# A ViT tower on one core: the routed layer asks for the weights of slots 1 to 3 after the first rows, and PE gets dummy products around the lists

## The chip, the cores and the metric

The kernel runs on one core of one Trainium2 chip. The metric is the device time of one execution in microseconds (us), lower is better.

## What is computed

A small vision tower on 16 images of 36 tokens with 192 channels (576 tokens), everything in fp32: patch embedding, attention, a soft mixture of 64 experts, a selective-scan layer, and last a routed layer with 8 experts, of which each token takes two. Only this last layer matters here:

```python
h = h + _L1_ffn_ref(_layernorm(h, axis=-1), ...)

def _L1_ffn_ref(hidden_states, ln_gamma, ln_beta, router_w, w1, w2):
    x = _layernorm(hidden_states, ln_gamma, ln_beta)
    tokens = x.reshape(-1, D)
    probs = softmax(tokens @ router_w)
    topw, topi = jax.lax.top_k(probs, 2)
    gates = ...                                  # the two weights, normalised, 0 elsewhere
    h = silu(einsum('td,edf->etf', tokens, w1))  # 192 -> 768, per expert
    y = einsum('etf,efd->etd', h, w2)            # 768 -> 192
    return residual + einsum('te,etd->td', gates, y)
```

## The kernel before, in words

The five engines run programs of their own, written by hand in source order and tied by semaphores (`wait_ge`, `then_inc`). SP issues nearly all plain DMAs; an SP instruction that waits holds back every DMA behind it. POOL issues the indirect DMAs (gather and scatter of rows).

The routed layer sorts the 1152 token-expert pairs into 16 slots of 128 rows (`NSLOT`), each slot of one expert. Around the change it goes like this.

- **The lists.** DVE finds each token's two experts (L992 to L1010). PE counts them with two products (L1393, L1395; semaphore `ranked`). DVE works out each pair's slot and place and writes ten tiles `at_lo` (L1033), then which expert each slot has (L1034 to L1036, `slots_known`). PE multiplies `at_hi` and `at_lo` ten times as they come (L1398); the result, copied by DVE (L1038) and transposed by PE (L1401), gives the row numbers to gather (`take`, L1040) and to scatter (`give`, L1042).
- **The weights.** SP waits for `slots_known` (L366). `load_weights` (L357) reads a slot's expert from memory into a register and issues two DMAs: the up weights (L360, 96 x 1536 floats) and the down weights (L361, 128 x 1152 floats), 0.59 MB each. There are `NB` = 4 buffers, `f1s` and `f2s`. The first four slots' weights are asked for in one go (L367 to L369). In the loop behind, the up weights of slot s + 4 wait for slot s's up product (`up_done`), its down weights for slot s's down product (`down_done`).
- **The rows.** POOL gathers a slot's 128 rows (98 KB) from DRAM into `slx` (L492), four ahead; then in turn it gathers for slot s + 4 once its buffer has been transposed (`slx_turned`), and scatters slot s's result (L497).
- **PE per slot.** `turn_slot` transposes the rows (L1408, waits for `slx_loaded` of that buffer), `up` makes 768 hidden values (L1418, 12 products in 24 records, waits for `f1_loaded` and for DVE's copy `slT_ready`), `down` makes the output (L1430, waits for `f2_loaded` and ACT's SiLU). In `slot_steps` the transposes are two slots ahead and the up product one slot ahead of the down product:

```python
for stage, ahead in ((turn_slot, 2), (up, 1)):
    if not (last and b + ahead >= NB):
        stage(r + (b + ahead) // NB, (b + ahead) % NB, slot + ahead)
down(r, b, slot)
```

`keep_clock(n, bank)` (L1092) issues n products of 128 x 512 whose result nobody reads. Before the change it is called elsewhere in the program only.

A matmul in fp32 shows as two records in the profile, so ten products at L1398 are 20 records.

Of the kernel before, what the change touches and what calls it, by code (L numbers as in the profile page):

```python
# [70 lines left out]
def build_tower(nc, patches, w_patch, consts, half_w, rows, cols, b1t, b2n, scan_w, w1q, w2q, f1, f2, out):  # L71
# [8 lines left out]
    with ctx:  # L80
# [3 lines left out]
        def sem(name):  # L84
            return ctx.enter_context(nc.semaphore(name))
# [151 lines left out]
        slx_loaded = [sem(f"slx_loaded{s}") for s in range(NB)]  # L237
# [48 lines left out]
        def slot_inputs(half, n):  # L286

            c, p0, m, _, e = XS_PARTS[n]
            bs = slice(half * HALF, (half + 1) * HALF)
            if c == 1:  # L290
                src = ps[XS_BANKS[half][1]][p0:p0 + m, 0:4 * NE].rearrange("p (b a) -> p b a", b=HALF)
            else:
                src = ps[XS_BANKS[half][0]][:, e:8 * NE:2].rearrange("p (b a) -> p b a", b=HALF)
            return XS[p0:p0 + m, :, c, e, bs].rearrange("p a b -> p b a"), src
# [5 lines left out]
        def _(sp_):  # L300
# [56 lines left out]
            def load_weights(b, slot):  # L357

                e = sp_.value_load(slot_expert[0:1, ds(slot, 1)], min_val=0, max_val=NX - 1)
                yield sp_.dma_start(f1s[b][0:H], f1[ds(e, 1), :, :, :].rearrange("a p k n -> (a p) k n")).then_inc(f1_loaded[b], 16)  # L360
                yield sp_.dma_start(f2s[b], f2[ds(e, 1), :, :, :].rearrange("a p k n -> (a p) k n")).then_inc(f2_loaded[b], 16)  # L361
# [3 lines left out]
                sp_.dma_start(rows_in[TP * k:TP * (k + 1), :].rearrange("(t p) d -> p t d", t=TT), tk).then_inc(tokens_stored, 16)  # L365
            sp_.wait_ge(slots_known, 1)  # L366
            for b in range(NB):  # L367
                for _ in load_weights(b, b):
                    pass  # L369
            with sp_.Fori(0, NSLOT // NB - 1) as r:  # L370
# [718 lines left out]
        def _(pe):  # L1089
            mm, tr = nc.tensor.matmul, nc.tensor.transpose  # L1090

            def keep_clock(n, bank):  # L1092


                for _ in range(n):
                    mm(ps[bank][:, :], ones[:, :], hw[:, 0, 0:512], start=True, stop=True)
# [296 lines left out]
            mm(ps[6][:, 0:NE6], tri, seg[:, 1:NE6 + 1], start=True, stop=False)  # L1393
            pe.wait_ge(chosen, 2)
            mm(ps[6][:, 0:NE6], one_tile, before, start=False, stop=True).then_inc(ranked, 1)  # L1395
            for j in range(TOPK * TT):
                pe.wait_ge(lo_ready, j + 1)
                ins = mm(ps[7][0:NSLOT, 0:128], at_hi[:, j, :], at_lo[:, j, :], start=(j == 0), stop=(j == TOPK * TT - 1))  # L1398
            ins.then_inc(list_step, 1)
            pe.wait_ge(list_step, 2)  # L1400
            tr(ps[0][:, 0:NSLOT], held, ident[0:NSLOT, 0:NSLOT]).then_inc(list_step, 1)  # L1401

            def turn_slot(r, b, slot):
                pe.wait_ge(slx_loaded[b], 16 * r + 16)
                if not (isinstance(slot, int) and slot < 2):
                    pe.wait_ge(slT_ready, slot - 1)
                for k in range(2):
                    ins = tr(ps[b % 2][0:H, k * 128:(k + 1) * 128], slx[b][:, k * H:(k + 1) * H], ident)  # L1408
                ins.then_inc(slx_turned, 1)
# [130 lines left out]
```

## Time and profile before

| | us |
|---|---|
| median of 3 runs | 513.07 (512.02 to 513.07) |
| the profiled execution | 512.82 |
| its span in the profile | 511.0 |
| routed layer in that span, from the last product of the layer before to the end | about 388 to 511 |

The profile is that of one execution. Its times count from the start of the span. PEclk is the clock granted to TensorE as a share of full speed: 1.00 is 2.4 GHz and 0.50 is 1.2 GHz. The DMA share is how busy the core's 16 DMA engines were on average in a stretch. "SPq" stands for SP's issue of a DMA. Of a DMA the time to landing counts from its issue to the increment of its semaphore.

### The profile page before, as it was taken

The numbers are of one execution on the slowest core, as the hardware profiler recorded it, in microseconds if no ns is written. First come the engines' busy times: TensorE is split into PE (matmuls) and PEld (weight loads), VectorE is DVE, ScalarE is ACT, GpSimd is POOL, SyncE is SP. The second block draws the span as 40 slices with busy tenths as digits, with TensorE's granted clock in tenths as the row PEclk, the third lists the DMA queues.
The fourth block names the chain that finished last, engine by engine and source line by source line (L and its number), as shares of the span: only waits on it lengthen the run. The fifth ranks groups of instructions, "written<-read, shape, count | busy, mean of one in ns | idle before, by whom it ended". The sixth has DMA issues, their size and how long they took to land.

```text
span 511.0 us, 7591 instructions
## 1 busy us (share of the span) xinstructions
PE 359.4 (70%) x2839; PEld 265.1 (52%) x2839; DVE 225.2 (44%) x562; ACT 117.7 (23%) x264; POOL 94.7 (19%) x140
## 2 busy tenths in 40 slices
PE   6868993086776657566663796877697449999990
PEld 5746782053454433223232454544476349999990
DVE  2365667985111100100021948899997532122113
ACT  1023431023111100101010047655712101221210
POOL 4004422702000000003300200000014122343320
PEclk9979998577998997858786898999899659999996
DMA  8999400001999999999992000000000497999913
GB/s 328 439 422 433 195 2 2 0 0 27 409 421 437 419 437 424 423 437 427 427 351 50 17 18 1 0 1 1 1 0 1 143 300 207 285 268 264 281 44 119
DMA packets 19479, 108.07 MB, mean 211 GB/s; under 512 B 3580, under 2 KB 10492, under 8 KB 15228
## 3 DMA queue, kind: packets, MB, share of 16 engines
q1 hardware_dynamic: 16812, 103.89, 53.9%
q0 software_dynamic: 1536, 3.15, 2.2%
q10 hardware_dynamic: 1104, 0.67, 0.4%
q8 instruction: 17, 0.28, 0.2%
q14 instruction: 10, 0.08, 0.0%
HBM read 103.47 MB, written 3.78 MB: 210 GB/s over the span
## 4 chain that ended last, share of the span: by engine, by line
PE 44%; DMA 20%; DVE 20%; issue 6%; ACT 6%; SPq 3%; POOL 1%; DVEq 0%; POOLq 0%; ACTq 0%
DMA ring<-in_w1q_dram 7%; PE ps L1418 7%; DMA ys_dram<-ar 6%; DVE ring L942 5%; DMA ring<-rows_in,ring 5%; PE ps L1257 4%; PE ps L1243 4%; PE ps L1430 4%; PE ps L1110 3%; PE ps L1287 2%; DVE ring L935 2%; PE ps L1132 2%; SPq L318 2%; PE ps L1151 2%; DVE ar L720 2%
## 5 line engine op out<-in xcount | busy, mean ns | idle before, releaser
L1257 PE MATMUL ps<-ring,ar 128*32 128x192 f32 x768 | 45.6, 400 | 25.7 <-ACT ar L580 15.1
L1243 PE MATMUL ps<-ring,ar 128*32 128x384 f32 x384 | 40.4, 559 | 15.3 <-DMA ring<-in_w1q_dram 13.5
L1257 PEld LDWEIGHTS ps<-ring,ar 128*32 128x32 f32 x768 | 31.8, 132 | 36.3 <-DMA ring<-in_w2q_dram 15.1
L1418 PE MATMUL ps<-ring 128*128 128x128 f32 x384 | 48.0, 284 | 0.0
L1418 PEld LDWEIGHTS ps<-ring 128*128 128x128 f32 x384 | 46.7, 201 | 0.0
L871 DVE TENSOR_TENSOR ar<-ps,b 128x384 f32<-128x384 f32 x16 | 8.9, 558 | 64.6 <-PE ps L1247 64.6
L1349 PE MATMUL ps<-ring,cst 128*128 128x288 f32 x96 | 27.7, 436 | 12.9 <-DVE ring L948 12.9
L1430 PE MATMUL ps<-ring 128*128 128x192 f32 x192 | 33.7, 326 | 0.0
L876 DVE COPY ar<-ps 128x192 f32<-128x192 f32 x16 | 5.7, 357 | 61.6 <-PE ps L1257 61.6
L1058 DVE COPY ring<-ps 128x192 f32<-128x192 f32 x16 | 5.7, 357 | 59.5 <-PE ps L1430 59.5
L942 DVE TENSOR_TENSOR_SCAN ring<-ring 128x1152 f32<-128x1152 f32 x12 | 30.6, 2552 | 2.4 <-ACT ring L643 2.4
L1243 PEld LDWEIGHTS ps<-ring,ar 128*32 128x32 f32 x384 | 14.0, 121 | 33.9 <-issue 33.7
L578 ACT ACTIVATE ar<-ps 128x384 f32<-128x384 f32 x16 | 7.9, 491 | 102.8 <-PE ps L1243 102.8
L1430 PEld LDWEIGHTS ps<-ring 128*128 128x128 f32 x192 | 30.9, 190 | 0.0
L1349 PEld LDWEIGHTS ps<-ring,cst 128*128 128x128 f32 x96 | 18.5, 201 | 21.6 <-DVE ring L948 17.0
L667 ACT ACTIVATE ring<-ps 128x512 f32<-128x512 f32 x16 | 9.6, 597 | 76.5 <-PE ps L1418 76.5
L497 POOL DMA_INDIRECT rows_out<-ring x16 | 15.8, 987 | 53.3 <-DVE ring L1058 53.3
L454 POOL COPY ar<-ar 128x192 f32 x14 | 4.9, 348 | 109.2 <-PE ps L1243 109.2
L1322 PE MATMUL ps<-ring 128*128 128x288 f32 x64 | 20.9, 450 | 6.1 <-ACT ring L624 6.0
L1119 PE MATMUL ps<-cst,ar 72*96 72x72 f32 x48 | 5.7, 266 | 27.5 <-DVE ar L720 22.1
L430 POOL TENSOR_TENSOR ar<-ar,cst 96x432 f32<-96x432 f32 x16 | 14.2, 907 | 52.1 <-DVE ar L778 34.8
L523 ACT ACTIVATE ar<-ps 96x144 f32<-96x144 f32 x24 | 5.7, 286 | 76.3 <-PE ps L1119 76.3
(237 smaller groups left out, 622.0 us busy)
## 6 DMA issues: line engine op xcount, KB each, us to landing
ring<-in_w1q_dram SPq DMA_DIRECT2D x16, 2304.0 KB, 29.3
ring<-in_w2q_dram SPq DMA_DIRECT2D x16, 2304.0 KB, 31.8
ring<-in_f_dram SPq DMA_DIRECT2D x32, 576.0 KB, 7.5
ring<-in_patches_dram SPq DMA_DIRECT2D x3, 576.0 KB, 6.1
ring<-in_scan_w_dram SPq DMA_DIRECT2D x1, 1531.5 KB, 22.8
ys_dram<-ar SPq DMA_DIRECT2D x64, 12.0 KB, 26.2
rows_in<-ring SPq DMA_DIRECT2D x2, 480.0 KB, 3.5
hw<-in_half_w_dram SPq DMA_DIRECT2D x1, 840.0 KB, 9.1
```

The lines of the kernel that those rows point to most:

```text
L318: sp_.dma_start(ys_dram[ds(QUAD * quad + q, 1), :, :].rearrange("a b d -> (a b) d"), ysb[p0:p0 + B, s, :]).then_inc(ys_stored[s], 16)
L430: ins = nc.gpsimd.tensor_tensor(kbd[0:H, g, :, :], kT[:, g:g + 1, PAIR * t:PAIR * (t + 1)].to_broadcast([H, 6, PAIR]), cst[0:H, C_HEAD:C_H ...
L497: gp.indirect_dma_start(out=rows_out, out_offset=bass.IndirectOffsetOnAxis(ap=give[:, slot:slot + 1], axis=0), in_=sly[slot % NB], in_offs ...
L720: yield V.tensor_scalar(dst[:, t, :], x[t], mv[0:p, t0 + t, 0:1], rs[3][0:p, t0 + t:t0 + t + 1], SUB, MULT)
L942: V.tensor_tensor_scan(hst[k % 2], dA[k % 2], dBu[k % 2], 0.0, MULT, ADD).then_inc(scan_done, 1)
L1110: ins = mm(ps[t][0:PAIR, 0:D], pat[:, k, PAIR * t:PAIR * (t + 1)], wpa[:, k, :], start=(k == 0), stop=(k == KP - 1))
L1243: ins = mm(ps[s % 2][32 * j:32 * j + 32, 0:NFT * 128], XSq[s % 2][:, a, c, :], w1s[s][:, a, c, fh * NFT * 128:(fh + 1) * NFT * 128], start ...
L1257: ins = mm(ps[4 + s % 2][32 * q:32 * q + 32, 0:D], hg[:, t, g0:g0 + 2, :].rearrange("p g b -> p (g b)"), w2s[s][:, q, fh * NFT + t, :], st ...
L1322: mm(ps[6 + n % 2][:, 0:TH], sel[n], xd, start=True, stop=True).then_inc(bc_done, 1)
L1349: ins = mm(ps[3 + c][:, 0:TH], ident, hC[(k - 1) % 2][:, j * TH:(j + 1) * TH], start=(g == 0 and j == 0), stop=(g == NS // NG - 1 and j == ...
L1418: ins = mm(ps[bank + 2 * (b % 2)][:, c * 128:(c + 1) * 128], f1s[b][:, k, f * 128:(f + 1) * 128], slT[b % 2][:, k, :], start=(k == 0), sto ...
L1430: ins = mm(ps[6 + b % 2][:, 0:D], gT[b % 2][:, f, :], f2s[b][:, f, :], start=(f == 0), stop=(f == KF - 1))
```

## The change

SP now waits, between the weights of slot 0 and those of slot 1, until the gathered rows of slots 0 and 1 have landed. PE gets two dummy products between the counting and the list product, and four after the list's transpose, all into bank 4 (`keep_clock(2, 4)`, `keep_clock(4, 4)`).

```diff
@@ -365,6 +365,9 @@
             sp_.wait_ge(slots_known, 1)
             for b in range(NB):
+                if b == 1:
+                    sp_.wait_ge(slx_loaded[0], 16)
+                    sp_.wait_ge(slx_loaded[1], 16)
                 for _ in load_weights(b, b):
                     pass
@@ -1393,12 +1396,14 @@
             mm(ps[6][:, 0:NE6], one_tile, before, start=False, stop=True).then_inc(ranked, 1)
+            keep_clock(2, 4)
             for j in range(TOPK * TT):
                 pe.wait_ge(lo_ready, j + 1)
                 ins = mm(ps[7][0:NSLOT, 0:128], at_hi[:, j, :], at_lo[:, j, :], start=(j == 0), stop=(j == TOPK * TT - 1))
             ins.then_inc(list_step, 1)
             pe.wait_ge(list_step, 2)
             tr(ps[0][:, 0:NSLOT], held, ident[0:NSLOT, 0:NSLOT]).then_inc(list_step, 1)
+            keep_clock(4, 4)
```

PE's own order around the lists, before; the names in brackets are the semaphores that the instruction waits for:

```order
L1393 MATMUL ps<-ring 128x48 [waits chosen]
L1395 MATMUL ps<-ring 128x48 [waits chosen]
L1398 MATMUL ps<-ring 16x128 [waits lo_ready] x10
L1401 MATMUL ps<-cst,ring 128x16 [waits list_step]
L1408 MATMUL ps<-cst,ring 96x128 [waits slx_loaded0,routed_padded,lists_ready]
```

and with the change, where every line number is 3 to 5 higher:

```order
L1396 MATMUL ps<-ring 128x48 [waits chosen]
L1398 MATMUL ps<-ring 128x48 [waits chosen]
L1099 MATMUL ps<-hw,ones 128x512 x2
L1402 MATMUL ps<-ring 16x128 [waits lo_ready] x10
L1405 MATMUL ps<-cst,ring 128x16 [waits list_step]
L1099 MATMUL ps<-hw,ones 128x512 x4
L1413 MATMUL ps<-cst,ring 96x128 [waits slx_loaded0,routed_padded,lists_ready]
```

Two dummy products stand between the counting products and the list product, four between the list's transpose and the transposes of slot 0's rows.

SP's order at the first weights, with the change; of before the only difference here is that the second load of an expert's number has no wait:

```order
L359 TENSOR_LOAD ring [waits slots_known]
L359 ISA x2
L360 ISA
L360 DMA ring<-in_f_dram 96x1536
L361 DMA ring<-in_f_dram 128x1152
L359 TENSOR_LOAD ring [waits slx_loaded1,slx_loaded0]
L359 ISA x2
L360 ISA
L360 DMA ring<-in_f_dram 96x1536
L361 DMA ring<-in_f_dram 128x1152
```

All of SP's later loads stand behind that wait.

## Rows read from the trace of the kernel before

**Rows 1.** The chain of waits, 400 to 423: start us, us, what.

```profile
401.07 4.43 PE ps L1398 x20
...
408.67 7.94 DMA ring<-rows_in,ring
...
417.32 5.12 PE ps L1418 x24
```

**Rows 2.** Timeline: start us, us, engine line op out<-in xcount, idle before and its releaser.

```profile
282.47 1.88 PE L1096 MATMUL ps<-hw,ones 128*128 128x512 f32 x4
...
397.45 0.63 PE L1395 MATMUL ps<-ring 128*128 128x48 f32 x2
...
400.73 2.05 DVE L1033 TENSOR_SCALAR ring<-ring 128x128 f32<-128x128 f32 x10
...
416.66 0.66 PE L1408 MATMUL ps<-cst,ring 128*96 128x128 f32 x2 [1.43 <-DMA ring<-rows_in,ring]
...
422.54 2.73 PE L1418 MATMUL ps<-ring 128*128 128x128 f32 x23
```

**Rows 3.** Timeline, PE: up products of slots 2, 7, 12 and 15.

```profile
427.39 2.84 PE L1418 MATMUL ps<-ring 128*128 128x128 f32 x24
...
451.64 2.84 PE L1418 MATMUL ps<-ring 128*128 128x128 f32 x24
...
477.39 2.84 PE L1418 MATMUL ps<-ring 128*128 128x128 f32 x24
...
491.72 2.84 PE L1418 MATMUL ps<-ring 128*128 128x128 f32 x24
```

**Rows 4.** Timeline, SP: weights of slot 0, up weights of slot 1.

```profile
404.46 0.37 SPq L360 DMA_DIRECT2D ring<-in_f_dram  x1
404.94 0.36 SPq L361 DMA_DIRECT2D ring<-in_f_dram  x1
406.08 0.33 SPq L360 DMA_DIRECT2D ring<-in_f_dram  x1
```

**Rows 5.** Landings: up weights of slots 0, 1; the quickest gather; the last scatter but one.

```profile
L360 SPq DMA_DIRECT2D ring<-in_f_dram x1: 367/367/367, 404.5 to 404.5; - x1
...
DMA to landing us min/median/max: 4.8/4.8/4.8
...
L360 SPq DMA_DIRECT2D ring<-in_f_dram x1: 332/332/332, 406.1 to 406.1; - x1
...
DMA to landing us min/median/max: 7.0/7.0/7.0
...
L492 POOL DMA_INDIRECT ring<-rows_in,ring x1: 979/979/979, 429.3 to 429.3; - x1
...
DMA to landing us min/median/max: 5.6/5.6/5.6
...
L497 POOL DMA_INDIRECT rows_out<-ring x1: 972/972/972, 497.2 to 497.2; - x1
...
DMA to landing us min/median/max: 2.3/2.3/2.3
```

**Rows 6.** Windows: us, busy of PE, PEld, DVE, ACT, POOL, PEclk, DMA share, GB/s.

```profile
288.00:290.00 2.00, 1.81 (x6) 0.97 (x7) 1.91 (x10) 0.05 (x1) 0.00 (x0) 0.82 0.01 2
404.00:406.00 2.00, 1.63 (x9) 0.89 (x6) 0.28 (x1) 0.00 (x0) 0.00 (x0) 0.67 0.31 46
408.00:410.00 2.00, 0.00 (x0) 0.00 (x0) 0.00 (x0) 0.00 (x0) 1.39 (x3) 0.69 1.07 342
422.40:427.30 4.90, 4.90 (x41) 4.87 (x40) 0.72 (x2) 1.37 (x3) 0.00 (x0) 1.00 0.63 178
427.30:451.60 24.30, 24.30 (x193) 24.12 (x191) 5.02 (x15) 4.91 (x10) 9.85 (x10) 1.00 0.91 266
451.60:477.40 25.80, 24.92 (x193) 23.96 (x192) 5.61 (x16) 4.91 (x10) 9.80 (x10) 1.00 1.02 265
405.40:486.80 81.40, 70.22 (x524) 68.41 (x524) 17.84 (x52) 13.74 (x28) 27.57 (x28) 0.92 0.96 266
```

## The prediction, made before the changed kernel was run

> **What bounds the kernel now.** I read the chain of waits first, in order of time, from the last residual addition to the routed layer. It runs through DVE's routing arithmetic, the product that makes the lists, then the gather of slot 1's rows, and from there through PE for all 16 slots. Of the pieces there two are long for what they do [rows 1]: the 20 records of L1398 take 4.43 us, and between the issue of slot 1's gather and its landing lie 7.94 us. The first up product then takes 5.12 us, where a later one takes 2.7 us [rows 1, 2]: PE is at its lower clock (0.50 in the slices before, 1.00 after).
>
> The timeline says why the rows are late. SP asks for slot 0's weights at 404.46 and 404.94, and 0.8 us after each slot for the next one's [rows 4]; all eight transfers, 4.72 MB, are in the queue by 410. The gathers come behind them in time and beside them on the same 16 DMA engines. Slot 1's weights land 7.0 us after issue where slot 0's took 4.8, and nobody can use them, since PE has no rows until 416.66 [rows 2, 5].
>
> The windows give the rest of the stage in three parts [rows 6]. From 422.4 to 427.3 the DMA engines have room (share 0.63). From 427.3 to 451.6 they are at 0.91 and PE is never idle: (451.64 - 427.39) / 5 = 4.85 us per slot [rows 3]. From 451.6 to 477.4 they are at 1.02, PE waits for rows, and a slot takes (477.39 - 451.64) / 5 = 5.15 us. So the stage is bound by PE while a lead in transfers lasts, and by transfers after that. That decides how much of an earlier start is kept.
>
> **Part 1, the two dummy products before the list product (L1398).** PE finishes L1395 at 398.08 and idles until DVE's first `at_lo` at 401.07 [rows 2]. Four records of such products took 1.88 us, mostly at the higher clock [rows 2]; L1418 tells what the lower one makes of a stretch, 5.12 against 2.7 us, about 1.9 times. So they take some 3.6 us here: from 398.1 to 401.7, which keeps L1398 waiting 0.6 us. In return the clock should rise during L1398. In the row of before it rose near 405.3 (0.67 over 404 to 406 [rows 6]), some 4.2 us after PE's work began at 401.07; counted from 398.1 that is 402.3, and if it takes as long as from slot 1's transposes on (416.66 to about 422.2, the end of a product at the lower clock [rows 1, 2]) it is 403.6. Taking 402.9, five to six of the 20 records are done at 0.22 us each (4.43 / 20), the other 14 go at 0.112 us (2.7 / 24): the end is 404.5 instead of 405.50. **Term: -1.0 us** on the chain up to the gathers. Bounds: +0.6 (no rise in time) and -1.4.
>
> **Part 2, four dummy products after the list's transpose.** They stand where PE would wait anyway: 405.0 to about 408.8 at 0.94 us each. They write the bank ps4, which slot 1's up product overwrites later, and nobody reads it, so their own cost is nothing; if rows came before 408.8 they would delay the first transpose by the difference, and rows before 409 need a landing of under 3 us. What they buy is the clock of slot 0's up product, 5.12 - 2.7 = 2.4 us. In the trace of before the clock had fallen by the end of 408 to 410 (0.69 [rows 6]), some 3 us after the list's transpose; with the dummies the pause before slot 0's rows is 1 to 2 us. Against it stands 288 to 290 [rows 6], where it fell (0.82) although PE was busy for 1.81 of 2 us, after a pause of 2.2 us. I give the higher clock 6 in 10. It is worth little here, as part 3 shows.
>
> **Part 3, SP's wait before slot 1's weights.** It is a wait added: behind it on SP's queue stand the loads of slots 1, 2, 3 and all later ones, and behind them only PE's up and down products. POOL's gathers and DVE's lists don't wait for SP. What remains in the DMA queues when the gathers are issued is slot 0's 1.18 MB. At the 266 GB/s of the whole stretch [rows 6] that is 4.4 us from about 405.4: it is gone near 410.
>
> The gather of slot 1 is then issued at 407.7 instead of 408.67 (part 1). What its landing takes without contention no gather of before shows. Its nearest rows [rows 5]: 2.3 us for an indirect transfer of the same size in the other direction with the DMA engines nearly idle, 5.6 us for the quickest gather seen under load, 7.94 for this one. I take 3.3, nearer the idle row because the other traffic ends around 410 by itself: rows of slot 1 at 411.0 (bounds 410.0 and 413.3) instead of 416.61. From SP's end of an issue to the next slot's issue are 0.8 us [rows 4], so slot 1's up weights are asked for at 411.8 and land after 4.7 us, as slot 0's did with an empty queue (4.8; bound 7.0): 416.5.
>
> PE meanwhile: transposes at 411.1, slot 0's up product at 411.4, over at 414.2, or at 416.7 with the lower clock. Slot 1's up product starts at 416.5 to 417.0 instead of 422.54 [rows 2]. **Term, with part 1's in it: -6.0 us.** The first up product at the lower clock would cost 0.4 us, since it waits for weights then.
>
> The Trainium skill ("DMA: Bandwidth & Descriptors", "Anatomy of one DMA") gives one transfer 2.0 us plus its bytes at 436 GB/s. For 98 KB that is an estimate of 2.2 us, and the idle row of 2.3 agrees; for one slot's 1.18 MB it is 2.7 us of data time, and there this trace disagrees, with 265 GB/s at a share of 1.02. Going by that section of the Trainium skill, transfers would never bind and the next term would be nothing.
>
> **Part 4, what the stream takes back.** Slot 2's up weights land about 4.3 us after slot 1's, at 420.8, ahead of their use at 421.5; slots 3 and 4 likewise with under a us to spare. So the start is ahead by 6 but the lead of the transfers is gone: before, four slots lay in memory when PE ended slot 0, now one does. The share is near 1.0 from the start, gathers take 8 us, and the pace of 5.15 us begins at about slot 4 and not at slot 7: 3 x 0.30 = **+0.9 us**. The bytes say the same: from 412.9 to the landing of slot 15's up weights go 29 halves of 0.59 MB plus some 26 row transfers of 98 KB, 19.7 MB. At 265 GB/s that is 74.3 us, 487.2; it was needed at 491.72 [rows 3], so this bounds the gain at 4.5. At 266 / 0.96 = 277 GB/s it is 71.1 us, 484.0, a bound of 7.7. The tail from slot 15 on is PE and the last scatters, untouched.
>
> **Sum.** -6.0 + 0.9 = -5.1 us on a profiled execution of 512.82 us (span 511.0): 507.7 us. The median of the runs, 513.07, lies 0.25 above; I leave the sum as it is.
>
> **The rivals.**
> *A, the forecast:* gain 4 to 6, 507.7 us, chance 0.50.
> *B, the stream doesn't bind:* PE goes on at 4.85 us up to slot 7 as before; for it speaks the share of 0.91 in which it did so, against it that a lead was being eaten there. 512.8 - 6.0 = 506.8, or 505.5 with rows at 410.0. Chance 0.15. The 436 GB/s of the Trainium skill ("DMA: Bandwidth & Descriptors", "Anatomy of one DMA") lead here too.
> *C, half of it:* rows at 413.3 (landing 5.6), weights at 418 to 419.5: gain 3 to 4 at slot 1, less 0.9 to 1.5: about 510.2 us. For it: no gather of before took under 5.6. Chance 0.17.
> *D, slower:* the landing doesn't fall at all, since the wait is not contention but the gather's own time. Rows at 407.7 + 7.9 = 415.6, slot 1's weights asked for at 416.4 and there at 421.2, 1.3 us before 422.54. But the engines have lain nearly idle for 7 us, PE has no lead at all, and the pace of 5.15 us holds from slot 1 to slot 15: 421.2 + 14 x 5.15 = 493.3 where it was 491.72, so 1.6 us later, 514.4 us. It decides where slot 1's rows land after about 414 (14 x 5.15 = 72.1 before 491.72, less 5.5 from rows to weights). Against it: the scatter of the same size that takes 2.3 us once the engines are idle [rows 5]. Chance 0.07.
> *E, the dummy products don't do what they are for:* no rise before the list's end, so +0.6 for -1.0; all the rest shifts by 1.6: 509.3 us. Chance 0.11.
>
> **The numbers.** About 1.0 us, 0.2%, is what a measurement of this kernel can tell from no change. The range of 505.0 to 511.0 takes in A, C, E and most of B, and leaves out D and the ends. Faster 0.88 (A, B, E and nearly all of C), within 0.2% 0.06 (the rest of C and a mild D), slower 0.06 (D).
>
> **What would show it.** Right: L1398's last record ends near 404.5; the granted clock is 1.00 over 404 to 409; gathers of slots 0 and 1 land within 4 us; two SP issues at 404.5 to 405, the next at 411 to 413; PE idle for 1 to 2 us before slot 1's up product; a pace of over 5 us from slot 4 or 5. Wrong: a landing of slot 1's rows after 414, a DMA share under 0.9 after 420, or up products from slot 2 on that wait for weights; those would mean that the stream, not the rows, sets the end.

## The result and the profile after

| | before | with the change |
|---|---|---|
| median, 20 runs each | 514.05 us (510.98 to 520.92) | 511.12 us (508.28 to 514.46) |
| ratio | | 0.9947, 95% interval 0.9921 to 0.9973 |
| profiled execution, span | 512.82, 511.0 | 510.32, 508.5 |

By the ratio the change gains 2.7 us of 514, about half of the 5.1 forecast; 511.12 lies 0.1 us outside the range. Part of that is the yardstick, whose median came out 1 us higher with more runs. The larger part is a gain that the routed layer makes and gives back.

The time that the layers before it take differs between profiled executions: the first counting product (L1393, now L1396) starts anywhere from 396.2 to 400.3 us. In the two profiles here it starts 0.8 us earlier with the change (396.21 against 396.99), which the change can't have caused; that is 0.8 of the 2.5 us between them. So from here on times inside the routed layer are counted from that product, and "the stage" is from it to the end of the span.

| us after the first counting product | before | before again | change | change again |
|---|---|---|---|---|
| list product ends | 8.5 | 8.5 | 7.3 | 7.1 |
| slot 1's up product starts | 25.55 | 25.96 | 19.76 | 19.70 |
| slot 15's up product starts | 94.73 | 95.37 | 93.23 | 92.56 |
| pace, slots 3 to 13, us per slot | 5.00 | 5.02 | 5.43 | 5.29 |
| stage | 114.0 | 115.3 | 112.3 | 111.8 |

The chain of waits with the change shows the head start, where [rows 1] had 4.43, 7.94 and 5.12:

```profile
397.30 3.55 PE ps L1099 x4
400.84 2.65 PE ps L1402 x20
...
405.18 4.65 DMA ring<-rows_in,ring
...
411.37 4.54 PE ps L1423 x24
...
422.74 8.88 DMA ring<-rows_in,ring
```

The two dummy products fill the wait for `at_lo`, the list product takes 2.65 us, and the rows are in flight for 4.65 us. But the chain already holds the next gather: 8.88 us, longer than any of the kernel before's in this profile (at most 8.4). The timeline of the same kernel:

```profile
396.21 0.66 PE L1396 MATMUL ps<-ring 128*128 128x48 f32 x2 [3.90 <-DVE ring L1011]
...
410.89 0.34 SPq L360 DMA_DIRECT2D ring<-in_f_dram  x1
...
415.97 2.84 PE L1423 MATMUL ps<-ring 128*128 128x128 f32 x24
...
489.44 2.84 PE L1423 MATMUL ps<-ring 128*128 128x128 f32 x24
```

SP asks for slot 1's weights at 410.89 and its product starts at 415.97, 5.8 us earlier than in [rows 2] once both are counted from their counting product. Slot 15's starts at 489.44, only 1.5 us earlier than in [rows 3]. Where most of the 4.3 us went, PE's waits between 405 and 498 tell (us in total, times, longest), first with the change, then before:

```profile
PE ps L1413 <- DMA ring<-rows_in,ring: 7.0, 6, 2.2
```

```profile
PE ps L1408 <- DMA ring<-rows_in,ring: 10.7, 4, 8.5
```

With the change there are six waits for rows, and behind the first, of 2.2 us, 4.8 us remain. Before there were four; 8.5 and 1.4 us of them were for the rows of slots 0 and 1, and only 0.8 us came later. The windows show the hole that SP's wait makes, and the saturation behind it (columns as in [rows 6]):

```profile
408.00:410.00 2.00, 0.04 (x1) 0.07 (x2) 0.00 (x0) 0.00 (x0) 1.70 (x2) 1.00 0.77 274
410.00:412.00 2.00, 1.21 (x9) 0.97 (x10) 1.50 (x5) 0.00 (x0) 1.01 (x2) 0.94 0.40 84
412.00:416.00 4.00, 4.00 (x24) 4.00 (x24) 2.46 (x6) 0.65 (x2) 0.06 (x1) 0.60 0.92 283
425.00:480.00 55.00, 50.24 (x387) 48.56 (x386) 10.89 (x31) 9.81 (x20) 20.13 (x21) 1.00 1.03 264
```

The kernel before in that last stretch:

```profile
425.00:480.00 55.00, 54.12 (x422) 52.95 (x421) 11.36 (x33) 10.87 (x23) 21.61 (x22) 1.00 0.96 264
```

The same 264 GB/s, but now at a share of 1.03 instead of 0.96. The DMA view of the stretch (last column: median us to landing) says what else is different; first the weights with the change, then before:

```profile
ring<-in_f_dram SPq DMA_DIRECT2D x21, 576.0 KB, 11.9
```

```profile
ring<-in_f_dram SPq DMA_DIRECT2D x22, 576.0 KB, 7.5
```

Weights now spend 11.9 us between issue and landing. At one half slot per 2.7 us that is more than four transfers under way, where before it was three.

### The profile page after: what moved, and what is told of

Read it like the earlier page. It is cut to its first block, busy times and chain, and to the rows that moved or that the text cites. A ratio compares the mean times of both kernels' runs of the same rounds, so it can differ in the third digit from the quotient of the medians.

```text
span 508.5 us, 7616 instructions
## 1 busy us (share of the span) xinstructions
PE 362.1 (71%) x2851; PEld 265.8 (52%) x2851; DVE 225.5 (44%) x562; ACT 118.0 (23%) x264; POOL 94.8 (19%) x140
## 4 chain that ended last, share of the span: by engine, by line
PE 39%; DMA 24%; DVE 20%; issue 6%; ACT 5%; SPq 3%; POOL 2%; DVEq 0%; POOLq 0%; ACTq 0%
DMA ring<-rows_in,ring 8%; DMA ring<-in_w1q_dram 7%; DMA ys_dram<-ar 6%; DVE ring L945 5%; PE ps L1423 5%; PE ps L1260 4%; PE ps L1246 4%; PE ps L1113 3%; PE ps L1435 3%; DVE ring L938 2%; SPq L318 2%; PE ps L1135 2%; DVE ar L723 2%; PE ps L1154 2%; PE ps L1325 2%
## 5 line engine op out<-in xcount | busy, mean ns | idle before, releaser
L1260 PE MATMUL ps<-ring,ar 128*32 128x192 f32 x768 | 43.7, 388 | 25.7 <-ACT ar L583 15.1
L1352 PEld LDWEIGHTS ps<-ring,cst 128*128 128x128 f32 x96 | 18.3, 198 | 21.4 <-DVE ring L951 17.0
L433 POOL TENSOR_TENSOR ar<-ar,cst 96x432 f32<-96x432 f32 x16 | 14.2, 907 | 51.8 <-DVE ar L781 34.5
```

Of the source, the lines that this page charges most:

```text
L433: ins = nc.gpsimd.tensor_tensor(kbd[0:H, g, :, :], kT[:, g:g + 1, PAIR * t:PAIR * (t + 1)].to_broadcast([H, 6, PAIR]), cst[0:H, C_HEAD:C_H ...
L1260: ins = mm(ps[4 + s % 2][32 * q:32 * q + 32, 0:D], hg[:, t, g0:g0 + 2, :].rearrange("p g b -> p (g b)"), w2s[s][:, q, fh * NFT + t, :], st ...
L1352: ins = mm(ps[3 + c][:, 0:TH], ident, hC[(k - 1) % 2][:, j * TH:(j + 1) * TH], start=(g == 0 and j == 0), stop=(g == NS // NG - 1 and j == ...
```

## The experiments

Two theories and their rivals. **Theory 1:** once PE starts early, the stage is bound by transfers; the rivals say that one part of the change earned it all or that the gathers' place in POOL's order binds. **Theory 2**, formed after the first eight runs: many transfers under way at once make the DMA engines slower. All numbers below are from one profiled execution each, and a ratio with its interval is from timed runs beside the kernel before. A profiled execution is not always typical of its kernel: among the timed runs of the same kernel it was the longest of 8 in e17 (513.50 us, median 509.71) and the second longest of 10 in e8 and e14, and the shortest in e5, e7, e11 and e18. L15 stands for the start of slot 15's up product, counted as above (before 94.7 and 95.4, change 93.2 and 92.6).

**e1: the wait alone.** Both `keep_clock` calls dropped.

```diff
-            keep_clock(2, 4)
-            keep_clock(4, 4)
```

> The routed stage is counted from the start of the first counting product (396.99 before, 396.21 with the change) to the end of the span: 114.0 us before, 112.3 with the change. This kernel keeps SP's wait and drops both groups of dummy products. Theory 1 (the stage is bound by transfers once PE has started early): the lists take 1.7 us longer than with the change, slot 1's up product starts some 21 us after the first counting product (25.6 before, 19.8 changed), the pace of slots 3 to 13 is again near 5.4 us, the stage 113.3 to 113.8. Rival (the dummies earned all of it, the wait nothing): slot 1's up product at 21 as well but the stage at 114 or more.

Ratio 0.9970 (0.9941 to 0.9998). Slot 1's product at 20.4, pace 5.29, L15 93.5, stage 112.7, 0.6 less than expected; the lists took 1.3 us longer than with the change (8.5 against 7.3), not the 1.7 of this expectation and the next. The start is almost as early as with the whole change, and the saturated pace is there. The wait alone earns something at slot 15 too: 1.3 to 1.9 us against the two executions of before.

**e2 and e6: the dummy products alone.**

```diff
-                if b == 1:
-                    sp_.wait_ge(slx_loaded[0], 16)
-                    sp_.wait_ge(slx_loaded[1], 16)
```

> Dummy products only, SP asks for all four slots' weights at once as before. Theory 1: rows come 1 to 2 us earlier than before (lists 1.7 us shorter, gathers still 7 to 8 us in flight), slot 1's up product at 23.5 to 24.5, pace near 5.0 us as before since the lead of four slots is kept; the stage 112 to 113, so no worse than the whole change. Rival (the wait is what brings the gain, and more of it survives): the stage stays at 113.5 or more.

> Dummy products only, once more. First time: slot 1's up product 23.4 us after the first counting product, pace 4.86 us, stage 110.7, 280 GB/s at a share of 1.01. Theory 1 (the lead of four slots keeps the stage at PE's pace): stage 110.5 to 111.5 again, pace under 4.95. Rival (chance of one execution): a pace of 5.0 or more as before the change, stage 112 to 112.6.

Ratios 0.9932 (0.9886 to 0.9979) and 0.9978 (0.9952 to 1.0003). Slot 1's product at 23.4 and 23.5, about as expected; pace 4.86 and 4.96; L15 91.2 and 92.3; stage 110.7 (112 to 113 was expected) and 111.4. So without SP's wait PE starts slot 1's product 3.7 to 3.8 us later than with it and is at slot 15 no later, in these executions 0.2 to 2.0 us earlier. The window of e2 and its weights:

```profile
425.00:480.00 55.00, 55.00 (x434) 54.46 (x433) 11.33 (x33) 11.38 (x24) 21.58 (x22) 1.00 0.97 280
```

```profile
ring<-in_f_dram SPq DMA_DIRECT2D x22, 576.0 KB, 6.3
```

PE is busy for all 55 us, and 280 GB/s pass at a share below 1, more than the change gets at 1.03. In timed runs the two kernels can't be told apart: 0.9932 and 0.9978 here, the second with an interval that reaches 1, against 0.9947 and 0.9951 (e5) for the change.

**e5: the change again.**

> The change once more, unaltered, to see how far the routed stage (112.3 us from the first counting product to the end), its pace (5.43 us over slots 3 to 13) and the rate of the transfers (257 to 267 GB/s) vary between profiled executions. If the pace comes from the order of the work it is 5.3 to 5.5 again; if it is chance of one execution it may be anywhere from 4.9 to 5.5.

Ratio 0.9951 (0.9925 to 0.9977); pace 5.29, L15 92.6, stage 111.8. The saturated pace came again, at the lower edge of what was expected, and e1 and e3 have it too (5.29, 5.27): it belongs to the order of the work.

**e12: the kernel before again.**

> The kernel before, once more, as a yardstick for its stage (114.0) and pace (5.00) in a second profiled execution. If the stage varies by under 0.7 us as the other repeats did, 113.3 to 114.7.

Ratio 1.0023 (0.9986 to 1.0060). Pace 5.02, L15 95.4, stage 115.3, outside what was expected by 0.6. Half of the difference to the first execution is in L15, the other half behind it (19.9 us instead of 19.3), where nothing was changed. L15 is the better measure. Between two executions of one kernel it differs by 0.3 us (e14, e17), 0.7 (before, and the change) and 1.1 (e2, e6), and once by 3.3 (e13, e16), so a difference of about a us from one pair of profiles means little.

**e15: without the second group of dummies.**

```diff
-            keep_clock(4, 4)
```

> The change without its second group of dummy products. With it the clock was high until 411.9 and slot 0's up product took 4.5 us. Without it: lists as with the change (end 7.1 to 7.3 us after the first counting product), slot 0's up product 5.1 to 5.3 us long, slot 1's up product 0.6 us later (20.3 to 20.4), slot 15's unchanged within 0.5 us (92.6 to 93.4), since transfers and gathers set the pace in between. If the second group matters: slot 15's up product at 93.8 or later.

Ratio 0.9944 (0.9910 to 0.9978). Slot 0's product took 5.5 us, slot 1's started at 21.1 (later than expected), L15 was 92.7. The second group of dummies is worth nothing that can be seen at slot 15 or in the ratio. With it, too, the clock went down, at 411.8, when slot 0's product was 0.4 us under way.

**e3: gathers two slots earlier, on the change.**

```diff
             for slot in range(NSLOT):
-                if slot + NB < NSLOT:
-                    take_rows(slot + NB)
+                for ahead in range(slot + NB + (2 if slot else 0), min(slot + NB + 3, NSLOT)):
+                    take_rows(ahead)
                 give_rows(slot)
```

> The change, with POOL issuing each later gather two slots earlier, before the scatters it stood behind. Theory 1a (bytes bind: 19.7 MB at 265 GB/s): PE no longer waits for rows but then for up weights, the pace falls only from 5.43 to about 5.2 us, the stage gains at most 2.4 us (the spare between the landing of slot 15's up weights, 487.0, and their use, 489.4): 110.0 to 111.3. Theory 1b (the gathers' place in POOL's order binds, the bytes don't): the pace falls to 4.85 to 4.95 us and the stage to 107 to 108.5. If neither: 112.3.

Ratio 0.9915 (0.9883 to 0.9947). L15 92.1, pace 5.27, stage 111.1. PE's waits after 425 are no longer for rows:

```profile
PE ps L1423 <- DMA ring<-in_f_dram: 1.2, 4, 0.5
```

That is 1a: the place of the gathers decided mostly what PE waits for. L15 comes 0.4 to 1.1 us earlier than with the change, not the 2.4 us that lay between the landing of slot 15's up weights and their use there, since those weights now land later themselves (91.8 us after the counting product instead of 90.8).

**e7: the same on the kernel before.**

> The kernel before, with each later gather issued two slots earlier by POOL, nothing else. Before, PE waited for rows at slots 8, 9 and 12, 1.5 us in all, with the up weights landed long before. If the gathers' place is what turned saturation into waits there, those waits go: pace 4.85, stage 114.0 - 1.5 = 112.5. If bytes bind there too, PE waits for weights instead and the stage stays above 113.5.

Ratio 0.9962 (0.9934 to 0.9989). No wait after the first, pace 4.85, L15 91.7, stage 110.8. That is 1.7 us more than expected. 1.6 of the gain came because slot 1's product started at 24.0 instead of 25.6, behind a product of slot 0 that took 4.2 us instead of 5.3; the rest is the waits. Here, where the lead of four slots is kept, the same edit does take PE back to its own pace.

**e4: half of the down weights,** the down product using them twice.

```diff
-                yield sp_.dma_start(f2s[b], f2[ds(e, 1), :, :, :].rearrange("a p k n -> (a p) k n")).then_inc(f2_loaded[b], 16)
+                yield sp_.dma_start(f2s[b][:, 0:NFT, :], f2[ds(e, 1), :, 0:NFT, :].rearrange("a p k n -> (a p) k n")).then_inc(f2_loaded[b], 16)
...
-ins = mm(ps[6 + b % 2][:, 0:D], gT[b % 2][:, f, :], f2s[b][:, f, :], start=(f == 0), stop=(f == KF - 1))
+ins = mm(ps[6 + b % 2][:, 0:D], gT[b % 2][:, f, :], f2s[b][:, f % NFT, :], start=(f == 0), stop=(f == KF - 1))
```

> The change, with only half of each slot's down weights loaded (the down product uses them twice, so this part of the computation is changed; PE's work is the same). Bytes per slot fall from 1.38 to 1.08 MB. Theory 1 (saturated DMA engines make the gathers late): gathers land in under 6 us, the pace is 4.85 us, the stage 112.3 - 10 x 0.55 = 106.8 or a little less. Rival (gathers take 8 to 10 us for a reason other than the load): they still do, the pace stays above 5.2 us.

Ratio 0.9831 (0.9776 to 0.9886). L15 88.7, stage 107.8, 1.0 more than forecast. Slots 1 to 4 still took 5.0 to 5.5 us each, with gathers of 8 us; then the backlog was gone. Its window and DMA rows from 450 to 470:

```profile
450.00:470.00 20.00, 20.00 (x159) 19.86 (x159) 4.23 (x13) 3.92 (x8) 8.42 (x9) 1.00 0.77 221
```

```profile
ring<-in_f_dram SPq DMA_DIRECT2D x5, 576.0 KB, 4.6
...
ring<-rows_in,ring POOLq DMA_INDIRECT x4, 4.5
```

Gathers of 4.5 us: it is the load that makes them late, and with less to carry most of the early start is kept (L15 4.5 us before the change's first execution).

**e8: SP released earlier, six dummies, gathers earlier.**

```diff
                 if b == 1:
-                    sp_.wait_ge(slx_loaded[0], 16)
-                    sp_.wait_ge(slx_loaded[1], 16)
+                    sp_.wait_ge(list_step, 4)
...
-            keep_clock(4, 4)
+            keep_clock(4, 4).then_inc(list_step, 1)
+            keep_clock(2, 4)
```

together with e3's edit; `keep_clock` now returns its last product.

> The change with three alterations meant to keep its early start without its hole in the stream: SP waits for the end of the fourth dummy product after the list's transpose (about 11.5 us after the first counting product) instead of the rows (13.9), two more dummy products follow, and gathers are issued two slots earlier. Theory 1 (bytes bind, the hole is what was lost): slot 1's weights asked for at 12.3 instead of 14.7, slot 0's up product at full clock, slot 1's up product at 18 to 19 us, 19.7 MB from 13.5 on at 265 to 275 GB/s: slot 15's up product at 86.5 to 89.5, stage 106 to 109. Rival (the early weights make the first gathers late again): rows of slots 0 and 1 land after 16, stage 110 or more.

Ratio 0.9928 (0.9896 to 0.9960). The early part went as planned: rows at 13.7 and 14.2 us, slot 0's product at the full clock in under 3 us, slot 1's at 18.3, 7.3 us before the kernel before. And then a pace of 5.41, L15 92.2, stage 111.3. Neither theory 1 with 265 to 275 GB/s nor the rival had this: the window shows a full share and a lower rate than the change's.

```profile
425.00:480.00 55.00, 51.56 (x392) 49.31 (x391) 10.29 (x30) 10.41 (x21) 18.66 (x19) 1.00 1.03 255
```

```profile
ring<-in_f_dram SPq DMA_DIRECT2D x20, 576.0 KB, 14.4
```

**e14 and e17: SP's release alone.** As e8 without the two extra dummies and without e3's edit.

> The change with one alteration: SP is released by the end of the fourth dummy product instead of by the rows. If the hole in the stream (DMA share 0.40 to 0.77 between 12 and 16 us after the first counting product) is what the change loses, filling it by 2.3 us of transfers brings slot 15's up product from 92.6 to 93.2 down to 90.5 to 91. If the saturated stretch behind it sets the pace whatever came before: slot 1's up product at about 19 and slot 15's at 92 to 93 again.

> SP released by the fourth dummy product, once more. First time slot 15's up product came at 94.3 us and the stage took 113.7, over a us more than with the release by the rows. If filling the hole really doesn't help because the saturated stretch only begins sooner: 92.5 to 94.5 again. If it was chance: 91 to 92.

Ratios 0.9930 (0.9903 to 0.9957) and 0.9910 (0.9878 to 0.9942). Slot 1's product at 19.8 and 20.1, L15 94.3 and 94.6, stage 113.7 and 114.0. In both profiles filling the hole moves slot 15 back by 1.1 to 2.0 us, at 255 and 262 GB/s. e14's window and weights:

```profile
425.00:480.00 55.00, 50.57 (x388) 48.92 (x387) 10.57 (x30) 9.98 (x21) 19.62 (x20) 1.00 1.03 255
```

```profile
ring<-in_f_dram SPq DMA_DIRECT2D x20, 576.0 KB, 11.3
```

The timed runs say otherwise: 0.9930 and 0.9910 against the change's 0.9947 and 0.9951, equal or better. The profiled executions were among the longest of their kernels, 512.69 us with a median of 510.53 and 513.50 with a median of 509.71, so they stand for the slow end. Whether the hole costs the change anything is therefore open; the ratios leave room for a us or two.

**e9 and e10: two transfers under way,** on the change and on e8's kernel.

```diff
             for b in range(NB):
...
+                if b >= 2:
+                    sp_.wait_ge(f1_loaded[b - 1], 16)
...
                     sp_.wait_ge(up_done, 2 * slot + 2)
+                    sp_.wait_ge(f1_loaded[(b - 1) % NB], 16 * (r + (b + 3) // NB) + 16)
```

> The change, with SP asking for a slot's up weights only once those of the slot before have landed, so that two to three weight transfers are under way and not four to six. Theory 2 (a deep queue makes the DMA engines slower: share 1.02 at 250 to 270 GB/s with landings of 12 to 15 us, against 0.92 to 1.0 at 278 to 295 GB/s with landings of 6 to 7): up weights land in 6 to 8 us, the rate is 280 or more at share 1, gathers take 6 to 7 us, the pace of slots 3 to 13 is 4.85 to 5.0 us, the stage 108 to 109.5 instead of 111.8 to 112.3. Rival (the rate is a property of the bytes and addresses; shallow queues are only the consequence of a slower consumer): landings shorten, but the pace stays at 5.3 to 5.4 and PE waits for up weights instead.

> The same limit on top of the kernel with the early release of SP, six dummy products and gathers two slots earlier (which ran at 248 to 254 GB/s, pace 5.41, stage 111.3, slot 1's up product at 18.3). Theory 2: the rate goes to 275 to 290 GB/s, the pace to 4.85 to 5.0, slot 15's up product at 86 to 89 instead of 92.2, the stage 105 to 108. Rival: pace 5.3 or more, stage 111 or more.

Both slower: 1.0113 (1.0053 to 1.0172) and 1.0043 (1.0008 to 1.0077), L15 99.1 and 97.5, pace 5.8 and 5.7. The rows of e10 tell why the forecast missed:

```profile
425.00:480.00 55.00, 49.89 (x371) 47.05 (x371) 10.29 (x30) 9.80 (x20) 17.89 (x19) 1.00 0.80 248
```

```profile
ring<-in_f_dram SPq DMA_DIRECT2D x20, 576.0 KB, 5.4
```

The engines stood idle for a fifth of the time, since the next issue now waits for a landing. Yet 248 GB/s at 0.80 is 310 per full share (a quotient, not a rate that any run reached), against 255 / 1.03 = 248 without the limit. The limit was too tight; that the rate per share rises under it speaks for theory 2.

**e13 and e16: three to four under way,** on e8's kernel.

```diff
                     sp_.wait_ge(up_done, 2 * slot + 2)
+                    sp_.wait_ge(f2_loaded[(b - 2) % NB], 16 * (r + (b + 2) // NB) + 16)
```

> As the kernel with early release, six dummies and gathers two slots earlier, with a looser limit: SP asks for slot s + 4's up weights once slot s + 2's down weights have landed, so three to four weight transfers are under way, where the unlimited one had five to six (share 1.03 at 250 GB/s, pace 5.41) and the tight limit two (share 0.72 to 0.88 at 213 to 265 GB/s, pace 5.6). Theory 2 (fewer at once go faster per busy share, the tight limit lost only by its holes): share 0.95 or more at 265 to 285 GB/s, pace 4.9 to 5.2, slot 15's up product at 87 to 90 us. Rival (the depth has no effect of its own): pace 5.4 again, slot 15's up product at 92 or later.

> The looser limit once more. First time: 507.9 us, ratio 0.987, slot 15's up product at 90.8 us after the first counting product, stage 109.8, with a slow patch of 5.7 to 6.7 us per slot at slots 8 to 11. If the limit to three or four transfers is worth what it seemed: slot 15's up product at 88.5 to 91, ratio 0.985 to 0.991. If it was chance: 92 or later and 0.993 as its unlimited twin.

Ratios 0.9869 (0.9799 to 0.9940) and 0.9854 (0.9814 to 0.9894), medians 507.9 and 506.5 us: the fastest kernel of the study, and e16's interval lies wholly below the change's and just below e8's. L15 90.8 and 87.4, pace 5.27 and 5.01, stage 109.8 and 106.6. The first execution had three slow slots in a row (5.7 to 6.7 us), the second only one of 5.8. e13's window and weights:

```profile
425.00:480.00 55.00, 51.66 (x400) 50.47 (x399) 11.27 (x33) 9.81 (x20) 18.01 (x19) 1.00 0.98 260
```

```profile
ring<-in_f_dram SPq DMA_DIRECT2D x21, 576.0 KB, 8.1
```

e16's window and DMA rows:

```profile
425.00:480.00 55.00, 54.21 (x421) 53.11 (x420) 11.28 (x33) 10.79 (x22) 18.65 (x19) 1.00 0.99 282
```

```profile
ring<-in_f_dram SPq DMA_DIRECT2D x22, 576.0 KB, 7.2
ring<-rows_in,ring POOLq DMA_INDIRECT x8, 6.4
```

One wait was added to e8's kernel, and 260 and 282 GB/s pass instead of 255, with less of the engines' time. The two executions of this one kernel lie 22 GB/s apart at nearly the same limit, so something besides the limit decides the rate as well. No run here shows what.

**e11 and e18: dummies and early gathers, no wait for rows;** e18 has e13's limit as well.

> Dummy products and gathers two slots earlier, no wait on SP. Each part alone gave 110.7 to 111.4. If they add (rows 1.2 us earlier, then never a wait): slot 1's up product at 22.5 to 23.5, pace 4.85, stage 109.8 to 110.8. If transfers bind: waits for up weights appear and the stage stays at 111.

> Dummy products, gathers two slots earlier, no wait for rows, and the looser limit. The kernel without the limit kept PE's pace of 4.85 us at landings of 10 to 12 us and a stage of 109.8. There the transfers were no bound, so the limit can give nothing: stage 109.5 to 110.5, landings of up weights 6 to 9 us. If the limit makes holes here too, waits for up weights appear and the stage goes over 111.

Ratios 0.9948 (0.9916 to 0.9979) and 0.9928 (0.9902 to 0.9955); L15 90.4 and 90.6, stage 109.8 in both, pace 4.85, no wait of PE after slot 1's rows, as forecast. Both profiled executions were the shortest of their kernels (508.21 us with a median of 510.96, 508.35 with 510.22), and the ratios can't be told from those of the dummies or of the early gathers alone. e11's window and weights:

```profile
425.00:480.00 55.00, 55.00 (x435) 54.60 (x434) 11.45 (x34) 11.23 (x23) 20.44 (x21) 1.00 1.03 274
```

```profile
ring<-in_f_dram SPq DMA_DIRECT2D x22, 576.0 KB, 11.0
```

PE's pace needs 1.38 MB per 4.85 us, 284 GB/s. e11 passes 274 and lives on its lead: its up weights landed 2.9 us before their use at slot 5 and 1.2 us before it at slot 14, and the stage ends before PE has to wait. So the limit has nothing to give here.

## Why the prediction was wrong

**Part 1 held.** The clock rose at 401.5, 5.3 us after the counting product (forecast 5.9). Four records of dummies took 3.55 us in the chain (forecast 3.6), the list product ended at 7.3 us (forecast 7.5), 1.2 us earlier than before.

**Part 2** came out on the less likely side, and it cost little, as argued. The clock was 1.00 up to 410 and fell at about 411.8; slot 0's product took 4.54 us. e15 shows the group to be worth nothing that can be seen. In e8 and e16, with six dummies there and SP's earlier release, the clock stayed at 1.00 and slot 0's product took 2.9 us.

**Part 3 held closely.** Slot 1's rows landed 13.9 us after the counting product (forecast 14.0), after 3.4 us (forecast 3.3); SP's next issue was at 14.7 (14.8); landing 4.7 us (4.7); slot 1's up product at 19.8 (19.5 to 20.0). The term of -6.0 measured -5.8, and -6.3 between the repeats. Two of its signs failed: slot 0's rows took 4.65 us to land, not under 4, and PE was not idle before slot 1's product, because slot 0's ran at the lower clock up to 415.91. One reading of before was inexact, at no cost: PE had slot 0's rows at 414.60 and waited until 416.66 for slot 1's, whose transposes stand ahead of the first up product.

**Part 4 is the step that failed: the term of +0.9 measured +4.3, and +3.5 between the repeats.** It took 5.15 us, the pace of a saturated stretch of before, for the pace of a stretch saturated throughout, and counted it for three slots only. The pace was 5.3 to 5.4 over ten slots, from slot 3 on. Two readings were at fault. First, the gathers of slots 5 to 15 took 8.0 to 9.8 us where the row taken said 7.9 to 8. From the start of an up product to POOL's issue of the gather four slots on are 6.8 us in both kernels, and from that gather's landing to the up product that it holds back 0.3: three slots' time must cover a gather plus 7.1 us. The gathers on which PE waited longest (slots 5, 8, 11 and 14) took 8.9 us on average, and (8.9 + 7.1) / 3 is 5.3; with 7.9 it would have been 5.0. e4 shows what stretches them: with half of the down weights they land after 4.5 us. Second, the bound by bytes stood in the text with two values, gains of at most 4.5 and 7.7, and the sum of 5.1 was left above the lower one. That one, at 265 GB/s, was right: slot 15's up weights at 487.2. They landed at 487.0 (issued at 475.42, 11.6 us to landing), in a trace that is 0.8 us early at its counting product, with PE 2.4 us behind them because of the gathers. A forecast of 4.5 from the bytes, less those 2.4, would have given 2.1. The agreement of 487.0 with 487.2 is partly chance: SP issues a load only when PE has freed its buffer, so this landing follows PE's pace too, and in e3 it came 1.0 us later.

**The rivals.** None was right as a whole. The time came out at C's, 510.2 us (profiled 510.32), but by luck and not by C's mechanism: rows and weights were as early as in A. D had the right second half, a pace over 5 us from the first slots to the last, and took it for no more than 5.15. B's premise, that the stream doesn't bind, is refuted for an early start by e3 and e8, where PE waits for weights at a share of 1.03.

The Trainium skill ("DMA: Bandwidth & Descriptors", "Anatomy of one DMA") was weighed as B's support. For a single gather beside little else it comes near: 2.7 us measured for slots 2 and 3, where it gives an estimate of 2.2. Its 436 GB/s no kernel came near in this stage: at most 282 over 425 to 480.

**What is shown and what is not.** Shown: load makes the gathers late (e4); once they are out of the way the transfers bind (e3, e8); in the profiles the dummy products alone have slot 15 as early as the whole change (e2, e6), and the timed runs don't contradict it; the limit to three or four transfers makes e8's kernel faster in timed runs (e16) and in its profiles brings back more than half of the early start (e13) or all of it (e16). Not shown: that the number of transfers under way is the cause, rather than their bytes or the way in which weights and rows mix; why it should cost throughput; whether the hole costs anything; and what the limit gives on the change itself, without the early gathers.

## What to carry to other kernels

An earlier start of the consumer is worth no more than the producer's lead allows: before crediting it, divide the remaining bytes by the rate of the saturated stretch, and take the answer as an upper bound. The wait and the dummies together bought 5.8 us at the front here and 1.5 at slot 15, no more than the dummies alone had there, since the same bytes then ran in a saturated stretch from the first slots on. Where the DMA share is at 1, landings take several times what a single transfer takes, and the rate is well below what the same engines reach elsewhere in the trace (here 264 against 428 GB/s), try a limit on the transfers under way, neither so tight that issue waits for the only one left, nor none.

## What the runs showed of the hardware

In the routed layer the rate per full share was lower where transfers spent longer under way. Over 425 to 480, in GB/s divided by share, with the median landing of the 0.59 MB transfers, at shares of 0.95 to 1.03:

- 282 to 289 at 6.3 to 7.2 us (e2, e6, e7, e16)
- 274 to 278 at 7.2 to 7.6 (e18, before twice)
- 248 to 266 at 8.1 to 14.4 (e13, e15, e11, e14, e17, the change twice, e1, e3, e8)

Within the last group there is no order: 248 at 11.3 us (e14) as at 14.4 (e8), 259 at 13.6 (e3). At a share of 0.80 and 5.4 us (e10) the quotient is 310. Counted from the first counting product instead of from the start of the span, none of them moves by more than 4. The pairs that differ by one wait only are e8 with e16 or e13 (248; 285, 265) and e11 with e18 (266; 274).

Many transfers under way do not cost throughput everywhere. In the soft mixture of experts, in the same trace of before, SP's loads are 2.36 MB each and take 34 us to land, and the engines pass 428 GB/s:

```profile
140.00:240.00 100.00, 65.23 (x841) 36.75 (x841) 10.39 (x24) 12.38 (x25) 5.64 (x16) 0.86 1.01 428
```

```profile
ring<-in_w1q_dram SPq DMA_DIRECT2D x10, 2304.0 KB, 34.0
```

There are no gathers beside them there, and each transfer is four times as large; which of the two matters no run here shows.

Gathers of 98 KB followed the load: 4.5 us at a share of 0.77 (e4), 6.4 in e16, 8.0 to 9.8 with the change. The Trainium skill ("DMA: Bandwidth & Descriptors", "Queues, rings and completion order") says that an engine takes its queues in turn, packet by packet; by that alone a gather's wait would not depend on how many transfers stand in the other queue. Here it grew with them at nearly the same share: a median of 6.7 us in e18 at 1.01, 8.2 in e11 at 1.03.
